# Moving one score pass behind two divides on VectorE in a two-layer transformer kernel

### Which function is being tuned?

```python
# layer 0: causal attention, gated residuals
mod = silu(condition) @ Wada + bada            # sh_a, sc_a, gt_a, sh_m, sc_m, gt_m
xm = layernorm(x, g1, be1) * (1 + sc_a) + sh_a
x = x + gt_a * attention(xm)                   # softmax(q k^T / 4, causal) v, then @ Wproj + bproj
xm = layernorm(x, g2, be2) * (1 + sc_m) + sh_m
x = x + gt_m * (gelu(xm @ W1 + b1) @ W2 + b2)
# layer 1: padding mask, no gates
x = x + attention(adaln(x, cond, w1a, b1a)) @ wo.T + bo
x = x + gelu(adaln(x, cond, w2a, b2a) @ w1.T + b1) @ w2.T + b2
```

### What was edited?

In stage g = 3 of every step VectorE's pass over the scores of sequence 7 (`shift(n, 7)`, a maximum and a difference) is issued after the divides of sequences 4 and 5 instead of ahead of them. The other stages and the other engines' programs stay as they are.

```diff
                 for g in range(1, BS // 2 + 1):
                     if g < BS // 2:
                         shift(n, 2 * g)
-                        shift(n, 2 * g + 1)
+                        if g < 3:
+                            shift(n, 2 * g + 1)
                     elif st.nxt and not st.late:
                         modulate_a(*st.nxt, m)
                     divide(n, 2 * g - 2)
                     divide(n, 2 * g - 1)
+                    if g == 3:
+                        shift(n, 2 * g + 1)
                     if st.mlp and g > 1:
                         finish_mlp_tile(g - 2)
                     rest_attnT(n, 2 * g - 2)
```

### What did one profiled run look like?

The page is one execution under the profiler, slowest core; times in us unless marked ns, Lnnn a source line. Parts: engine busy times, 40 slices in busy tenths (PEclk is TensorE's granted clock), DMA queues, the critical chain, the costliest instruction groups (busy, mean ns, idle before and its releaser), DMA issues.

```text
span 953.4 us, 18826 instructions
## 1 busy us (share of the span) xinstructions
PE 893.8 (94%) x7120; PEld 739.9 (78%) x7120; DVE 642.5 (67%) x1738; ACT 487.0 (51%) x897; POOL 205.0 (22%) x276
## 2 busy tenths in 40 slices
PE   6869979999999999999999999999999999988978
PEld 4757858878888787888778788887778888767857
DVE  5788666775848677684867668585766858566450
ACT  3446427364563737455472745547274554715521
POOL 3346013040121304021130302113030310312010
PEclk9969979999999999999999999999999999998989
DMA  9511020010201002000200002010020100000000
GB/s 311 153 45 45 1 45 1 2 25 2 67 2 26 1 2 67 2 25 1 55 15 1 26 1 68 1 26 2 1 67 1 26 2 26 1 1 2 1 23 23
DMA packets 24554, 28.42 MB, mean 30 GB/s; under 512 B 2000, under 2 KB 22224, under 8 KB 24464
## 3 DMA queue, kind: packets, MB, share of 16 engines
q1 hardware_dynamic: 24464, 27.21, 10.2%
HBM read 22.88 MB, written 4.33 MB: 29 GB/s over the span
## 4 chain that ended last, share of the span: by engine, by line
PE 66%; issue 13%; DVE 10%; ACT 8%; POOL 2%; DMA 1%; SPq 0%; DVEq 0%; POOLq 0%; ACTq 0%
PE bank_l L511 15%; PE bank_l L373 11%; PE bank_t L373 7%; PE bank_o L373 6%; PE bank_s L373 4%; PE bank_s L433 4%; PE bank_t L446 4%; PE bank_o L462 3%; PE bank_l L491 2%; DVE row_max L753 2%; ACT hid L1033 2%; ACT L1033 2%; PE bank_o L467 1%; PE bank_s L511 1%; DVE xn L661 1%
## 5 line engine op out<-in xcount | busy, mean ns | idle before, releaser
L511 PE MATMUL bank_l<-w,hid 128*128 128x256 f32 x960 | 234.5, 384 | 0.0
L511 PEld LDWEIGHTS bank_l<-w,hid 128*128 128x128 f32 x960 | 172.4, 191 | 20.6
L1033 ACT ACTIVATE hid<-bank_l,cols 128x512 f32<-128x512 f32 x128 | 84.7, 686 | 64.1 <-PE bank_l L373 59.7
L1012 ACT ACTIVATE probsT<-bank_t 128x512 f32<-128x512 f32 x128 | 70.0, 596 | 83.8 <-PE bank_t L446 83.8
L753 DVE TENSOR_REDUCE row_max<-bank_s 128x8 f32<-128x512 f32 x128 | 87.4, 683 | 32.5 <-PE bank_s L433 32.0
L1007 ACT ACTIVATE probs<-probs 128x512 f32<-128x512 f32 x128 | 77.2, 627 | 52.0 <-DVE probs L756 50.7
L774 DVE TENSOR_TENSOR attnT_lo<-bank_o,attnT_hi 128x128 fp32r<-128x128 f32 x128 | 31.9, 286 | 93.8 <-ACT attnT_hi L1018 92.5
L1127 POOL TENSOR_TENSOR rstd_a<-ve_a,half_neg 128x3 f32<-128x3 f32 (+1 forms) x32 | 22.0, 702 | 323.9 <-DVE ve_a L655 323.9
L756 DVE TENSOR_TENSOR probs<-bank_s,row_max 128x512 f32<-128x512 f32 x128 | 88.6, 692 | 4.4
L373 PE MATMUL bank_l<-xm_hi,w_hi 128*128 128x512 f32 x192 | 83.1, 433 | 5.8 <-ACT hid L1033 5.0
L462 PEld LDWEIGHTS bank_o<-vals,probsT 128*64 128x64 f32 x2048 | 65.7, 139 | 23.7 <-issue 21.7
(11 more groups left out here) (150 smaller groups left out, 1783.3 us busy)
## 6 DMA issues: line engine op xcount, KB each, us to landing
gate_a<-gate_table SPq DMA_DIRECT2D x16, 256.0 KB, 5.7
gate_m<-gate_table SPq DMA_DIRECT2D x16, 256.0 KB, 4.2
x_in<-in_x SPq DMA_DIRECT2D x7, 512.0 KB, 5.5
out<-x_attn SPq DMA_DIRECT2D x7, 512.0 KB, 3.2
w<-in_w SPq DMA_DIRECT2D x2, 1024.0 KB, 10.8
hid<-in_w SPq DMA_DIRECT2D x3, 512.0 KB, 3.6
hid<-in_wada SPq DMA_DIRECT2D x1, 1024.0 KB, 7.4
hid<-in_wqkv SPq DMA_DIRECT2D x2, 384.0 KB, 5.5
```

Of the source, the lines that this page charges most:

```text
L511: mm = pe.matmul(bank[:, 0:D], hid[:, c, t * P:(t + 1) * P], w2[l][:, c, :], start=(c == 0), stop=(c == MC - 1))
L1012: act.activation(probsT[:, s % 2, :], bank_t[s % 2][:, :], ACT.Copy).then_inc(probsT_ready, 1)
L1033: act.activation(hid[:, c, :], bank_l[c % 2][:, :], ACT.Gelu, bias=col(f"b1_{l}", c)).then_inc(gelu_done, 1)
```

### How fast was the old version?

| | |
|---|---|
| median of 3 runs | 956.01 us (954.79 to 957.1) |
| the profiled execution | 955.17 us, its span 953.4 us |
| mean granted TensorE clock | 0.979 |
| TensorE matmuls busy | 893.8 us, 94% |
| VectorE busy | 642.5 us, 67% |
| ScalarE busy | 487.0 us, 51% |
| GpSimd busy | 205.0 us, 22% |
| chain that ended last | TensorE 66%, issue 13%, VectorE 10%, ScalarE 8% |
| maximum (L753), x128 | 683 ns each |
| difference (L756), x128 | 692 ns each |
| exponential (L1007), x128 | 627 ns each |
| high part of the transposed attention (L1018), x128 | 275 ns each, ScalarE idle 93.2 us before them, for TensorE's L467 |

### What was expected?

The prediction took VectorE to set the pace where the change acts, with TensorE waiting. 8 x 0.35 + 8 x 0.25 = 4.8 us, taken as 4.3 for slack, gave 960.3 us, range 956.8 to 963.5.

### Did it help?

The kernel now needs 0.81% more time.

The changed kernel took 964.31 us (median of 6 runs, 962.26 to 967.31) against 956.64 us for the kernel before (6 runs, 954.79 to 958.46). The ratio is 1.0081 with a 95% interval of 1.0059 to 1.0103: slower by 7.7 us. The profiled execution of the changed kernel took 967.31 us with a span of 965.5 us and a granted clock of 0.972; before it was 955.17 us, 953.4 us and 0.979.

The account below looks back on a forecast made before the run.

Parts of the forecast that it names:

- The direction: Whole kernel: slower by over 0.2%, chance 0.80; within 0.2%, 0.12; faster by over 0.2%, 0.08.
- the first half of the mechanism: Stage 3: TensorE's 0.88 us wait moves from transposes to projection, about 0.35 us longer, behind ScalarE's exponential of sequence 7.
- Sixteen steps, half of each kind: 8 x 0.35 + 8 x 0.25 = 4.8 us: All steps: each layer 0 step loses 0.35 us, each layer 1 step 0.25 us, 4.8 us in all.
- where the change acts VectorE is the pacemaker and TensorE waits for it: At the transposes of sequences 4 and 5, TensorE idles 0.88 us in a layer 0 step until VectorE has divided.
- The 0.5 us that the prediction then took off for slack: Steps where TensorE has slack: some of the 4.8 us may be absorbed, so 4.3 us is taken.
- The other side that was named: MLP products hide ScalarE's delay: TensorE gains 0.3 us a step or more, ending near 952 us; faster by over 0.2%: 0.08.

### Why was the prediction wrong in size, and where its mechanism held?

**What made the kernel slower.** It took 964.31 us instead of 956.64, 7.7 us more. In the twelve middle steps (2 to 13) TensorE no longer waited at the transposes, but ScalarE ran the exponential of sequence 7 ahead of its reads of the transposed attention, and the projection came later: with VectorE's pass moved in these steps alone the kernel took 2.85 us more. In the four outer steps (0, 1, 14 and 15) the moved pass comes late by itself, and with the move in them alone the kernel took 4.2 us more. Together that is 7.05 of the 7.7 us; the remaining 0.6 us is inside the intervals.

**The direction and the first half of the mechanism held.** The prediction said that the transposes would no longer wait but that ScalarE, which runs the exponential of sequence 7 before it reads the transposed attention of 4 and 5, would hand the wait to the projection and lengthen it. It did: TensorE's idle time ahead of the transposes fell from 13.2 to 1.7 us and that ahead of the projections rose from 4.8 to 24.2 us. With ScalarE's exponential put behind the reads and nothing else altered, the kernel took 960.39 us, 3.9 us less than the changed kernel, and the middle steps, at full clock in both, went from 664.68 to 659.82 us.

**The step that failed is "Sixteen steps, half of each kind: 8 x 0.35 + 8 x 0.25 = 4.8 us".** It took two middle steps for all sixteen, and with them the premise that where the change acts VectorE is the pacemaker and TensorE waits for it. In the twelve middle steps that was so, and the term was slightly too large: they grew from 661.82 to 664.68 us, 2.9 us where the sum has 3.6. In a step of layer 0 the projection came 0.40 us later (step 9, counted from the value products: 4.75 instead of 4.35 us) and the step grew by 0.28 us, as part of it was absorbed later in the step; in a step of layer 1 the projection came 0.20 us later and the step grew by 0.19. The 0.5 us that the prediction then took off for slack is about what these steps absorbed.

**The main cause of the miss is in the four outer steps.** There the sum had 1.2 us; with the move in them alone the kernel took 960.87 us, 4.2 us over the 956.67 us of before. In steps 1, 14 and 15 TensorE did not wait at the transposes even before the change, so nothing could be won there. VectorE comes to stage 3 earlier than in the middle steps, as it has no variances of a next block to compute at the end of stage 2: its first pass starts 1.69 us before TensorE's products of the probabilities with the values, and 0.62 and 0.15 us before them in middle steps of layer 1 and layer 0. The divides that now stand first wait there for these products: VectorE idles 1.0 us, and the whole pass over sequence 7 is pushed behind this idle time. Before, that pass filled it. TensorE's wait at the projection went from nothing to 1.05 us in step 15, from 0.89 to 2.00 us in step 1 and from 0.23 to 1.35 us in step 14, at full clock: 3.3 us in three steps. With ScalarE's exponential behind the reads it stayed at 2.00 and 1.35 us in steps 1 and 14 and fell to 0.43 us in step 15, so among these three ScalarE's order has a part in step 15 alone. Step 0 is another case: at the same granted clock (0.85) it grew by 0.20 us with the move. What the clock added in the outer steps to reach 4.2 us was not taken apart.

**The clock takes a part, and the prediction had no term for it.** In the changed kernel's six runs the mean granted clock went from 0.977 (spans 960.5 and 960.8 us) to 0.972 (965.5 us). In its step 1, TensorE had idled 2.00 us ahead of the projection when the granted clock fell to half, 1.2 GHz, in the stretch from 123.8 to 127.2; before, that stage ran at full clock throughout. The Trainium skill, "TensorE: Matmul & The Clock Gate", section "Part 1: The HAM clock gate (the "warmup" mystery)", says that how busy TensorE has been lately decides between 1.2 and 2.4 GHz; the trace agrees on the two levels (0.50 and 1.00 of full clock). The clock also gave time back: step 14 was 64.02 us before and 64.11 after, though its projection came 1.1 us later in stage 3; TensorE was busy 0.92 us less in it for the same 442 matmuls, which fits a half-clock stretch that fell on fewer of them. The larger part of the loss is still the schedule's: the two runs of the changed kernel at 0.977 took 962.26 and 962.61 us, and the eight of before at 0.977, of 23 taken beside the experiments, 955.52 to 957.32 us, about 6 us less.

**The other side that was named, a gain kept because ScalarE's delay is hidden, did not come with this edit.** It needed ScalarE's order changed as well: with both orders changed in the middle steps alone the kernel took 954.14 us, a ratio of 0.9982 (0.9969 to 0.9995) to before.

### What carries over to other kernels?

When an instruction is moved behind others on one engine, follow it into the queue of the engine that consumes it: whatever stands behind the consumer there moves too, and the two orders may have to be changed together: here, in the middle steps, VectorE's order alone cost 2.85 us, and both orders changed gained 2.5. Work that fills an engine's wait for its producer costs nothing where it stands; put behind the waiting instruction, it ends later by the idle time and by what now runs ahead of it (here the projection behind it came 1.1 to 1.2 us later in steps 1, 14 and 15). Before multiplying a gain or a loss from one step of a loop, look at the first and last steps: there the engines stand differently to each other, and here a quarter of the steps made 4.2 of the 7.7 us, a part of it through the clock.

### What did the runs show of the hardware that was not expected?

The same wait cost the clock in two executions and not in a third. In step 1 TensorE idled 2.00 us ahead of the projection in three kernels: the changed one, the one with the move in the outer steps only, and the one with ScalarE's exponential behind its reads. In the profiled executions of the first two the granted clock fell to half shortly after, at 123.8 and 122.6; in that of the third it stayed full until 132.4. Windows of the kernel after, ahead of the fall and behind it:

```profile
118.00:123.80 5.80, 3.80 (x47) 3.15 (x47) 4.41 (x13) 1.38 (x4) 0.00 (x0) 1.00 0.00 0
123.80:127.20 3.40, 3.40 (x15) 3.22 (x15) 1.19 (x3) 1.19 (x2) 0.00 (x0) 0.50 0.00 0
```

And of the kernel with ScalarE's new order in every step, the wait and what followed it:

```profile
115.00:120.60 5.60, 3.66 (x45) 2.68 (x43) 4.40 (x14) 1.70 (x4) 0.00 (x0) 1.00 0.00 0
120.60:127.00 6.40, 6.32 (x62) 5.27 (x62) 3.31 (x11) 1.53 (x4) 0.00 (x0) 1.00 0.00 0
```

Where the clock fell in the changed kernel, the eight transposes of L446 behind the projection took 1.91 us; in the third kernel they took 1.03 us. So a longer wait can carry a further loss that shows in some executions only; what decides between them, these runs don't show. No trace shows the third kernel's other eleven runs, whose mean granted clocks were 0.970 to 0.977, so the clock may have fallen there in some of them.
